# Tile 0's adjacency moves from behind the fourth chunk of x to behind the second in the load queue

## The chip, the cores and the metric

The kernel runs on one core of one Trainium2 chip. The time is the device time in microseconds of one execution on that core; the figure compared is the median of several executions. PE is TensorE, DVE is VectorE, ACT is ScalarE, POOL is GpSimd, SP is SyncE, which here only issues transfers.

## What is computed

N = 4096 rows of D = 256 values, and an adjacency matrix of 4096 x 4096. A normalised graph layer comes first, a layer of eight experts with two active ones for each row after it:

```python
def _L0_gnn_ref(cur, incidence_m):
    mask = incidence_m > 0
    head = jax.lax.stop_gradient(mask.astype(incidence_m.dtype))
    head = head / jnp.maximum(jnp.sqrt(jnp.sum(head * head, axis=-1, keepdims=True)), EPS)
    inc = incidence_m + head
    edge_fea = inc @ cur
    edge_degree = jnp.sum(inc, axis=-1, keepdims=True)
    return edge_fea / edge_degree
...
x = x + _L0_gnn_ref(_layernorm(x, axis=-1), adj)
x = x + _L0_ffn_ref(_layernorm(x, axis=-1)[None], router_w, router_b, w1, b1, w2, b2)[0]
```

`_L0_ffn_ref` computes a softmax over `x @ router_w + router_b`, takes the best two experts of each row, and adds their outputs `relu(x @ w1 + b1) @ w2 + b2`, weighted by the two shares.

## The kernel before

The program has a graph stage and an expert stage. Every engine has its own instruction stream, written out by hand, and executes it in that order; semaphores are the only tie between the streams.

**The normalised x.** x is loaded in 8 chunks of 512 rows (512 KB each, `load_x`, line 706; in a chunk each partition holds four rows of 1 KB). Chunks 0 to 3 go to a tile of their own, `x_in`. Chunks 4 to 7 go into the fourth slot of the adjacency ring, `adj_tiles`. For each chunk DVE takes mean and variance (`ln_stats`, lines 1110 and 1113), ACT the root of the variance (`ln_root`, line 886), DVE the scale (`ln_norm`, lines 1120 and 1122); the rows are normalised by ACT (three of each four, `ln_apply`, line 894) and DVE (the fourth, line 1125). ACT then rounds them to the high part (`ln_high`, line 900) and DVE makes the low part (`ln_low`, line 1130). Both parts, `cur`, stay on chip for all of the graph stage.

**The graph stage.** The adjacency comes in 32 tiles of 128 rows (2048 KB each, `load_adj`, line 713; a partition gets one row of 16 KB), in a ring of four slots. A tile is processed in four groups of 1024 columns: ACT counts the entries above zero (`count`, line 909) and takes the root of the count (line 915); DVE adds the mask, scaled by the inverse root, to the tile (`incidence`, line 1147); PE transposes it (`transposes`, line 1464); ACT and DVE split the transposed group into a high and a low part (`split_hi`, line 921, `split_lo`, line 1162); PE multiplies both with `cur` (`products`, lines 1479 and 1484). Beside this the expert weights are loaded and split.

**The opening.** For tile 0 the streams of ACT and DVE interleave the eight chunks with tile 0's adjacency in an order written out by hand. DVE's begins as follows; every call there waits for what it reads, and all behind it wait with it:

```python
ln_stats(0)
ln_stats(1)
ln_norm(0)
ln_stats(2)
ln_norm(1)
ln_stats(3)
ln_low(0)
ln_norm(2)
bias_squares()
ln_low(1)
ln_stats(4)
```

ACT's goes: root 0, root 1, apply 0, high 0, root 2, apply 1, root 3, high 1, apply 2, one small root for `b_norm` (line 1024), `count(0, 0, 0)`, high 2, the other three counts of tile 0, root 4, apply 3, and so on. PE's first work on the adjacency is `transposes(0, 0, 0)`.

**The load queue.** SP issues all of these loads, in the order of its program, with one semaphore for each chunk and one for each slot of the ring. Before the part shown below it issues nothing. After the adjacency tiles 1 and 2 it issues three small stores of constants and goes on with tile 3, whose slot holds chunks 4 to 7 until ACT's `ln_high(7)` is done. ACT issues three small loads of its own at the start: the router's weights (`rw`), the first biases (`b_rows`) and the router's bias `rb`, 32 bytes broadcast to 128 partitions (line 880).

Of the kernel before, what the change touches and what calls it, by code (L numbers as in the profile page):

```python
# [29 lines left out]
def is_static(v):  # L30
    return isinstance(v, int)


def wait(eng, semaphore, value):


    if is_static(value) and value <= 0:
        return
    eng.wait_ge(semaphore, value)


def gnn_moe_kernel(nc, x, adj, router_w, router_b, w1, b1, w2, b2, out):
    N, D = x.shape
    E, _, F = w1.shape
    DC = D // P
    JC = N // P
# [8 lines left out]
    with ctx:  # L55
# [149 lines left out]
        def x_chunk(c):  # L205

            if c < 4:
                return x_in[:, c, :, :]
            return adj_t[:, RING - 1, (c - 4) * XCH * D:(c - 3) * XCH * D].rearrange("p (k d) -> p k d", d=D)
# [100 lines left out]
        def expert_of(i):  # L310
            return (i + 1) % E if is_static(i) else i + 1
# [31 lines left out]
        def load_expert(sp, e):  # L343
            sp.dma_start(w_res[:, e, :, :, :].rearrange("p m h w -> p m (h w)"), w_hl[e].rearrange("m p h w -> p m (h w)")
                         ).then_inc(w_arrived[e % 2], 16)
# [6 lines left out]
        def take(sp, s, r, rows_of):  # L352
            if not is_static(s) or XS <= s < FULL_TILES + 4:
                sp.wait_ge(product1, (s - 3) * (FC // 2))
                sp.sem_inc(sp_waited, 1)
                sp.wait_ge(scattered, (s - 3) * 32)
                sp.sem_inc(sp_waited, 1)
            row = sp.value_load(rows_of[0:1, bass.ds(s, 1)], min_val=0, max_val=TABLE_END)
            for h in range(2):
                sp.dma_start_transpose(x_t[:, r, :, h * P:(h + 1) * P], xs[bass.ds(row + h * P, P), 0:D].bitcast(F16)  # L360
                                       ).then_inc(x_landed[r], 16)
            sp.dma_start(meta[:, r, :, :], xs[bass.ds(row, TT), D:D + 2 + E].rearrange("(h p) c -> p h c", p=P)  # L362
                         ).then_inc(meta_landed[r], 16)
# [325 lines left out]
        def tiles_looped(eng, step, first, last):  # L689


            for i in range(first):
                for u in range(4):
                    step(4 * i + u, u, i)
            with eng.Fori(first, NT // 4 - last) as i:
                for u in range(4):
                    step(i * 4 + u, u, i)
            for i in range(NT // 4 - last, NT // 4):
                for u in range(4):
                    step(4 * i + u, u, i)  # L700

        @block.sync
        def _(sp):

            def load_x(c):
                sp.dma_start(x_chunk(c), x[c * XCH * P:(c + 1) * XCH * P, :].rearrange("(t p) d -> p t d", p=P)
                             ).then_inc(x_loaded[c], 16)

            def load_adj(t, u):
                wait(sp, transposed, GROUPS * (t - RING) + GROUPS)  # L710
                if is_static(t) and t == RING - 1:
                    sp.wait_ge(cur_hi_ready, NT // XCH)
                sp.dma_start(adj_t[:, u, :], adj[bass.ds(t * P, P), :]).then_inc(adj_loaded[u], 16)

            def load_res(t, u):
                wait(sp, part_x_ready, t - 1)
                sp.dma_start(x_res[:, u % 2, :], x[bass.ds(t * P, P), :]).then_inc(res_loaded[u % 2], 16)

            def load_weights(e, which):
                n = e * 2 + which  # L720
                if is_static(n) and n == 0:
                    sp.wait_ge(cur_ready, NT // XCH)
                wait(sp, w_parted, (n - 2) * 2 + 2)
                x_e = expert_of(e)
                src = (w1[bass.ds(x_e, 1), :, :].rearrange("o (c p) f -> p (o c) f", p=P) if which == 0 else
                       w2[bass.ds(x_e, 1), :, :].rearrange("o (c p) d -> p (o c) d", p=P))
                sp.dma_start(w_in[:, which, :].rearrange("p (c f) -> p c f", c=DC if which == 0 else FC), src
                             ).then_inc(w_loaded[which], 16)

            def store_weights(e, which):  # L730
                sp.wait_ge(w_parted, (e * 2 + which) * 2 + 2)
                sp.dma_start(w_hl[bass.ds(expert_of(e), 1), which, :, :, :].rearrange("o p h w -> p (o h) w"), w_parts[:]
                             ).then_inc(w_stored, 16)

            def load_batch(i):

                for b in range(2):
                    sp.wait_ge(xhl_stored[b], i * 32)
                    sp.sem_inc(sp_waited, 1)
                if not is_static(i) or i >= 2:  # L740
                    sp.wait_ge(row_scattered, (i - 1) * 128)
                    sp.sem_inc(sp_waited, 1)
                if is_static(i) and i == 1:
                    sp.wait_ge(ids_stored, 16)
                sp.dma_start(pay[:, :, 0:D + 1], xtab[bass.ds((i - 1) * (BT * P), BT * P), 0:D + 1].rearrange("(t p) d -> p t d", p=P)
                             ).then_inc(pay_loaded, 16)

            def step(t, u, i):
                if not is_static(t) or t + 3 < NT:
                    load_adj(t + 3, (u + 3) % 4)  # L750
                load_res(t, u)

                if u % 2 == 0:
                    if not is_static(i) or i >= 1:
                        store_weights(i - 1, u // 2)
                    load_weights(i, u // 2)
                if u == 3 and (not is_static(i) or i >= 1):
                    load_batch(i)
                if is_static(t) and t >= NT - 2:
                    if t == NT - 1:  # L760
                        sp.wait_ge(full_routed, 1)
                        sp.wait_ge(row_scattered, (NT // 4 - 2) * 128)
                        sp.wait_ge(inc_ready, GROUPS * t)
                        for s in range(2):
                            take(sp, s, s, full_row)
                    sp.wait_ge(w_stored, 16 * 2 * (t - NT + 3))
                    sp.wait_ge(transposed, GROUPS * t)
                    load_expert(sp, t - NT + 3)

            for c in range(NT // XCH):  # L770
                load_x(c)
                if c == 3:
                    load_adj(0, 0)
            load_adj(1, 1)
            load_adj(2, 2)
            sp.wait_ge(constants_set, 11)
            sp.dma_start(out[N:PADS, :].rearrange("(h p) d -> p h d", p=P), pad_rows[:, :, 0:D].bitcast(F32)).then_inc(pads_cleared, 16)
            sp.dma_start(xs[TABLE_END:TABLE_END + TT, :].rearrange("(h p) c -> p h c", p=P), pad_rows[:]).then_inc(pads_written, 16)
            sp.dma_start(xtab[:, D:D + 2].rearrange("(t p) o -> p t o", p=P), tok_ids[:]).then_inc(ids_stored, 16)
            tiles_looped(sp, step, 2, 1)  # L780
            sp_experts(sp)
# [813 lines left out]
```

## Time and profile before

| | |
|---|---|
| median of three executions | 927.05 us |
| lowest and highest | 926.09 and 927.71 us |
| the profiled execution: its time | 927.78 us |
| its span, first to last instruction | 925.9 us |
| mean granted TensorE clock | 0.992 of full speed |
| busy share of PE, DVE, ACT, POOL | 95%, 70%, 67%, 25% |

The span is what the profile's timeline covers; the rest of the profiled execution's time lies before and after it. The busy shares are means over stages that differ much, so the stages have to be read one by one. A time to landing is counted from the start of the issue to the completion of the transfer. In the table of waits a wait stands under what came last.

### The profile page before, as it was taken

The page shows a single profiled execution, that of the slowest core. Times are in us where ns is not written, and L with a number is a line of the kernel's source. Part 1 is how long each engine was busy: PE and PEld are TensorE (multiplying, and loading weights), DVE is VectorE, ACT ScalarE, POOL GpSimd, SP SyncE. Part 2 cuts the span into 40 slices and gives each one's busy share as a digit, 9 for nine tenths or more (in the row PEclk, how much of TensorE's full clock was granted, in tenths as well). Part 3 has the DMA queues.
Part 4 walks back from the last instruction along what each step waited for, and adds up shares of the span by engine and source line. Part 5 has one row for each costly group of instructions (what it writes and reads, how often), then busy time and mean ns, then how long its engine had stood idle before and what let it go on. Part 6 is the DMA issues. An engine that isn't in the chain of part 4 may idle for free.

```text
span 925.9 us, 22646 instructions
## 1 busy us (share of the span) xinstructions
PE 879.9 (95%) x6795; PEld 787.4 (85%) x6796; DVE 644.7 (70%) x1437; ACT 621.9 (67%) x1097; POOL 230.1 (25%) x189
## 2 busy tenths in 40 slices
PE   0799999999999999999999989999999999999994
PEld 0689899989899999898999878888888888888884
DVE  7978889889898898898989835554444444444442
ACT  6978777877786778677867584555665556655561
POOL 1000000412212304122123143643322233222332
PEclk9999999999999999999999999999999999999998
DMA  8684666586667765866656898355333333333362
GB/s 334 208 324 155 260 242 267 201 307 247 259 218 283 264 266 199 313 241 261 217 199 232 209 269 323 56 128 104 53 52 54 54 47 52 51 51 54 49 78 29
DMA packets 114205, 166.88 MB, mean 180 GB/s; under 512 B 62752, under 2 KB 102240, under 8 KB 106336
## 3 DMA queue, kind: packets, MB, share of 16 engines
q1 hardware_dynamic: 91568, 139.81, 44.6%
q0 software_dynamic: 13440, 18.36, 11.9%
q10 hardware_dynamic: 9136, 7.91, 2.6%
q8 instruction: 36, 0.59, 0.3%
q14 instruction: 25, 0.20, 0.1%
HBM read 112.13 MB, written 43.70 MB: 168 GB/s over the span
## 4 chain that ended last, share of the span: by engine, by line
PE 86%; SPq 4%; DVE 3%; DMA 2%; issue 2%; ACT 1%; POOL 0%; DVEq 0%; POOLq 0%; ACTq 0%
PE acc_ps L1479 23%; PE y_ps L548 19%; PE h_ps L529 18%; PE acc_ps L1484 12%; PE tr_ps L1464 11%; SPq L360 3%; PE lg_ps L1508 1%; DMA x_in<-in_x_dram 1%; ACT mask L909 1%; PE ep_ps L1499 1%; DVE cur L1130 1%; DMA expert_rows<-rows,slot_i 1%; SPq L362 1%; DVE inc_lo L1162 1%; DVE stats L1110 1%
## 5 line engine op out<-in xcount | busy, mean ns | idle before, releaser
L1479 PE MATMUL acc_ps<-cur,inc_hi 128*128 128x512 f32 x1024 | 367.5, 397 | 2.3 <-DVE inc_lo L1162 2.3
L1484 PE MATMUL acc_ps<-cur,inc_lo 128*128 128x256 f32 x1024 | 289.6, 288 | 0.5 <-DVE inc_lo L1162 0.4
L585 ACT ACTIVATE h_f<-h_ps,b_scaled,relu_scale 128x256 f32<-128x256 f32 x288 | 142.3, 560 | 152.7 <-PE h_ps L529 152.0
L1479 PEld LDWEIGHTS acc_ps<-cur,inc_hi 128*128 128x128 f32 x1024 | 192.4, 188 | 40.8 <-DVE inc_lo L1162 2.9
L921 ACT ACTIVATE inc_hi<-tr_ps 128x1024 fp32r<-128x1024 f32 x128 | 131.4, 1026 | 113.9 <-PE tr_ps L1464 113.2
L548 PE MATMUL y_ps<-w_resident,h_hl 128*128 x1728 | 197.0, 275 | 3.1 <-DVE xhl L641 3.1
L1484 PEld LDWEIGHTS acc_ps<-cur,inc_lo 128*128 128x128 f32 x1024 | 193.3, 189 | 2.5 <-DVE inc_lo L1162 1.0
L628 DVE TENSOR_TENSOR h_hl<-h_f,h_hl 128x1024 f16<-128x1024 f32 x72 | 88.1, 1225 | 153.6 <-ACT h_hl L594 153.6
L529 PE MATMUL h_ps<-x_t,w_resident 128*128 128x256 f16 x1728 | 194.5, 273 | 0.4 <-SPq L350 0.4
L548 PEld LDWEIGHTS y_ps<-w_resident,h_hl 128*128 128x128 f16 x1728 | 170.2, 99 | 24.3 <-issue 3.5
L1162 DVE TENSOR_TENSOR inc_lo<-tr_ps,inc_hi 128x1024 fp32r<-128x1024 f32 x128 | 155.9, 1218 | 48.2 <-ACT inc_hi L921 48.2
L529 PEld LDWEIGHTS h_ps<-x_t,w_resident 128*128 x1728 | 169.0, 98 | 20.3 <-issue 0.7
L1147 DVE SCALAR_TENSOR_TENSOR adj_tiles<-mask,rinv,adj_tiles 128x1024 f32<-128x1024 uint8 x128 | 163.5, 1278 | 0.0
L909 ACT ACTIVATE mask<-adj_tiles,mask_bias 128x1024 uint8<-128x1024 f32 x128 | 145.8, 1139 | 0.0
L1464 PE MATMUL tr_ps<-ident,adj_tiles 128*128 128x128 f32 x1024 | 134.3, 275 | 11.7 <-DVE adj_tiles L1147 11.7
L1464 PEld LDWEIGHTS tr_ps<-ident,adj_tiles 128*128 128x128 f32 x1024 | 120.7, 142 | 22.2 <-DVE adj_tiles L1147 12.5
L825 POOL TENSOR_TENSOR xhl<-tok,xhl 128x256 f16<-128x256 f32 x28 | 18.8, 672 | 389.8 <-ACT xhl L940 389.8
L675 POOL DMA_INDIRECT out_dram<-xhl,meta x36 | 59.2, 1645 | 123.7 <-DVE xhl L644 112.5
L675 POOL DMA_INDIRECT out_dram<-y_odd,meta x36 | 56.6, 1571 | 121.5 <-DVE y_odd L644 103.8
L836 POOL DMA_INDIRECT expert_rows<-rows,slot_i x56 | 77.9, 1391 | 18.1 <-issue 15.2
L594 ACT ACTIVATE h_hl<-h_f 128x1024 f16<-128x1024 f32 x72 | 76.1, 1056 | 2.3
L1216 DVE SCALAR_TENSOR_TENSOR w_parts<-w_in,w_scale,w_parts 128x1024 f16<-128x1024 f32 x28 | 35.7, 1276 | 0.0
(161 smaller groups left out, 542.3 us busy)
## 6 DMA issues: line engine op xcount, KB each, us to landing
adj_tiles<-in_adj_dram SPq DMA_DIRECT2D x32, 2048.0 KB, 8.0
w_in<-in_L_ffn_w_dram SPq DMA_DIRECT2D x16, 1024.0 KB, 8.3
split_weights<-w_parts SPq DMA_DIRECT2D x14, 1024.0 KB, 5.8
w_resident<-split_weights SPq DMA_DIRECT2D x7, 2048.0 KB, 11.0
tok<-in_x_dram SPq DMA_DIRECT2D x32, 128.0 KB, 7.8
out_dram<-tok ACTq DMA_DIRECT2D x32, 128.0 KB, 1.8
rows<-token_inputs SPq DMA_DIRECT2D x7, 514.0 KB, 8.1
token_inputs<-xhl ACTq DMA_DIRECT2D x28, 128.0 KB, 1.9
```

Of the source, the lines that this page charges most:

```text
L529: m = nc.tensor.matmul(o, w_res[:, bass.ds(e, 1), 0, wh, c * F + f * P:c * F + (f + 1) * P].rearrange("p o f -> p (o f)"), x_t[:, r, xh * ...
L548: m = nc.tensor.matmul(y_ps[:, half, u, :], h_hl[u][:, hh, f, half * P:(half + 1) * P], w_res[:, bass.ds(e, 1), 1, wh, f * D:(f + 1) * D]. ...
L585: nc.scalar.activation(h_f[:, f, :], h_ps[:, f, :], ACT.Relu, bias=b1s[:, bass.ds(e, 1), f], scale=ch[:, bass.ds(e, 1)]).then_inc(relu_rea ...
L628: V.tensor_tensor(h_hl[u][:, 1, fs, :], h_f[:, fs, :], h_hl[u][:, 0, fs, :], ALU.subtract).then_inc(h_lo_ready, 1)
L675: nc.gpsimd.indirect_dma_start(out[:, :], bass.IndirectOffsetOnAxis(ap=meta[:, r, half, 0:1], axis=0), y[u][:, half, :], None, compute_op= ...
L909: nc.scalar.activation(mask[:, u % 2, cols], adj_t[:, u % 4, cols], ACT.Sign, bias=mask_bias[:, 0:1], scale=MASK_SCALE, accum_out=cnt4[:, ...
L921: nc.scalar.activation(inc_hi[:, g % 2, :], tr_ps[:, g % 2, :], ACT.Copy).then_inc(hi_ready, 1)
L1147: nc.vector.scalar_tensor_tensor(a, mask[:, u % 2, g * GW:(g + 1) * GW], rinv[:, u % 2:u % 2 + 1], a, ALU.mult, ALU.add, accum_out=deg4[:, ...
L1162: nc.vector.tensor_tensor(inc_lo[:, g % 2, :], tr_ps[:, g % 2, :], inc_hi[:, g % 2, :].bitcast(F32), ALU.subtract).then_inc(lo_ready, 1)
L1464: m = nc.tensor.transpose(tr_ps[:, g % 2, j * P:(j + 1) * P], adj_t[:, u % 4, (g * GJ + j) * P:(g * GJ + j + 1) * P], ident[:])
L1479: return nc.tensor.matmul(acc, inc_hi[:, g % 2, j * P:(j + 1) * P], cur[:, jc, :, :].rearrange("p h d -> p (h d)"), start=(jc == 0), stop= ...
L1484: return nc.tensor.matmul(acc[:, 0:D], inc_lo[:, g % 2, j * P:(j + 1) * P], cur[:, jc, 0, :], start=False, stop=False)
```

## The change

In SP's stream the request for tile 0's adjacency is made after chunk 1 of x instead of after chunk 3. All the rest stays: the streams of the other engines, the semaphores, the buffers and the bytes.

```diff
             for c in range(NT // XCH):
                 load_x(c)
-                if c == 3:
+                if c == 1:
                     load_adj(0, 0)
             load_adj(1, 1)
             load_adj(2, 2)
```

The order in the queue before is x0, x1, x2, x3, adjacency 0, x4, x5, x6, x7, adjacency 1, adjacency 2; after it is x0, x1, adjacency 0, x2, x3, x4 and so on.

## Rows read from the trace of the kernel before

**Rows 1.** The page: span, and the chain that ended last, by engine.

```profile
span 925.9 us, 22646 instructions
...
PE 86%; SPq 4%; DVE 3%; DMA 2%; issue 2%; ACT 1%; POOL 0%; DVEq 0%; POOLq 0%; ACTq 0%
```

**Rows 2.** Busy us (x instructions) of PE, PEld, DVE, ACT, POOL by stretch, clock, DMA, GB/s.

```profile
9.00:44.00 35.00, 15.32 (x83) 12.84 (x84) 33.79 (x95) 33.41 (x59) 0.00 (x0) 1.00 0.81 279
...
50.00:150.00 100.00, 99.50 (x657) 89.16 (x658) 85.44 (x178) 77.91 (x137) 4.05 (x6) 1.00 0.63 235
...
300.00:500.00 200.00, 200.00 (x1350) 180.16 (x1349) 178.91 (x400) 153.53 (x266) 47.27 (x40) 1.00 0.64 235
```

**Rows 3.** The chain that ended last, in order of time: start us, us, what.

```profile
1.84 7.25 DMA x_in<-in_x_dram
...
9.12 1.42 DVE stats L1110 x4
```

**Rows 4.** Waits of DVE, 4 to 44 us: us in total, times, longest.

```profile
DVE stats L1110 <- DMA x_in<-in_x_dram: 4.0, 2, 3.7
```

**Rows 5.** Timeline of DVE: start us, us, engine, line, operation, and in brackets idle before.

```profile
8.44 0.41 DVE L1125 TENSOR_SCALAR cur_f<-x_in,mom,rstd 128x256 f32<-128x256 f32 x1
9.12 1.41 DVE L1110 BATCH_NORM_STATS2 stats<-x_in 128x6 f32<-128x256 f32 x4 [0.28 <-DMA x_in<-in_x_dram]
...
11.44 1.40 DVE L1110 BATCH_NORM_STATS2 stats<-x_in 128x6 f32<-128x256 f32 x4
...
13.16 1.19 DVE L1130 TENSOR_TENSOR cur<-cur_f,cur 128x1024 fp32r<-128x1024 f32 x1
...
16.86 1.40 DVE L1110 BATCH_NORM_STATS2 stats<-adj_tiles 128x6 f32<-128x256 f32 x4
```

**Rows 6.** Timeline of SP's issues: chunks 1, 2, 3, adjacency 0, chunk 4.

```profile
1.30 0.50 SPq L706 DMA_DIRECT2D x_in<-in_x_dram  x1
1.84 0.50 SPq L706 DMA_DIRECT2D x_in<-in_x_dram  x1
2.39 0.51 SPq L706 DMA_DIRECT2D x_in<-in_x_dram  x1
2.94 0.59 SPq L713 DMA_DIRECT2D adj_tiles<-in_adj_dram  x1
3.57 0.48 SPq L706 DMA_DIRECT2D adj_tiles<-in_x_dram  x1
```

**Rows 7.** The same five, asked one by one: KB, us from issue to landing.

```profile
x_in<-in_x_dram SPq DMA_DIRECT2D x1, 512.0 KB, 5.0
...
x_in<-in_x_dram SPq DMA_DIRECT2D x1, 512.0 KB, 7.2
...
x_in<-in_x_dram SPq DMA_DIRECT2D x1, 512.0 KB, 8.1
...
adj_tiles<-in_adj_dram SPq DMA_DIRECT2D x1, 2048.0 KB, 12.4
...
adj_tiles<-in_x_dram SPq DMA_DIRECT2D x1, 512.0 KB, 13.1
```

**Rows 8.** Two single microseconds, columns as in rows 2 (last: GB/s).

```profile
7.00:8.00 1.00, 0.00 (x0) 0.00 (x0) 0.97 (x5) 0.00 (x0) 0.00 (x0) 1.00 0.51 140
...
12.00:13.00 1.00, 0.00 (x0) 0.00 (x0) 0.96 (x5) 0.89 (x2) 0.00 (x0) 1.00 1.03 442
```

**Rows 9.** DMA queue of ACT, 6 to 8.6 us: packets, MB, share.

```profile
q10 hardware_dynamic: 143, 0.00, 2.7%
```

**Rows 10.** Timeline of ACT around its first count, and PE's first transposes.

```profile
14.87 1.58 ACT L894 ACTIVATE cur_f<-x_in,nmr,rstd 128x256 f32<-128x256 f32 x3 [0.35 <-DVE nmr L1122]
...
16.56 0.18 ACT L1024 ACTIVATE b_norm<-lg_ps 128x8 f32<-128x8 f32 x1
...
16.63 1.14 ACT L909 ACTIVATE mask<-adj_tiles,mask_bias 128x1024 uint8<-128x1024 f32 x1
...
26.28 1.97 PE L1464 MATMUL tr_ps<-ident,adj_tiles 128*128 128x128 f32 x8 [9.76 <-DVE adj_tiles L1147]
```

## The prediction

> **What bounds the kernel now.** I began with the page's chain that ended last, to see which engine carries the time: TensorE holds 86% of it, of a span of 925.9 us [rows 1]. An edit to the loads of the first microseconds is therefore felt only if it moves the moment from which TensorE runs without gaps. The busy times by stage show that moment [rows 2]: from 9 to 44 us PE is busy 15.3 of 35 us, while DVE is busy 33.8 and ACT 33.4 of 35; from 50 to 150 us PE is busy 99.5 of 100, and from 300 to 500 us all of 200. So the opening, up to about 44 us, runs at the pace of DVE and ACT, and what follows at that of PE. A microsecond lost in the opening can't be earned back while PE has no idle time to give.
>
> Next the chain in order of time, near the start [rows 3]: it goes through the transfer of an x chunk, from 1.84 to 9.09 us, and then straight into DVE's statistics at 9.12. By its issue at 1.84 that is chunk 2. In the table of waits DVE waits in the opening for nothing but this kind of transfer, twice, 4.0 us in total, 3.7 of them for the first chunk [rows 4]. DVE's own timeline shows why chunk 2 matters [rows 5]: the last operation of `ln_norm(0)` at 8.44, the statistics of chunk 2 at 9.12 after an idle of only 0.28 us, those of chunk 3 at 11.44, `ln_low(0)` at 13.16, and those of chunk 4 at 16.86. These are written in one fixed order, and DVE executes in that order.
>
> The last view is the queue. I asked for SyncE's issues [rows 6] and their times to landing [rows 7] one at a time, and added them up. Chunk 1 lands at 1.30 + 5.0 = 6.3, chunk 2 at 1.84 + 7.2 = 9.0, chunk 3 at 2.39 + 8.1 = 10.5, tile 0's adjacency at 2.94 + 12.4 = 15.3, chunk 4 at 3.57 + 13.1 = 16.7 us. They land in the order of issue, and the distances fit the sizes: 1.5 us for the 512 KB of chunk 3, 4.8 to 4.85 us for the 2048 KB of adjacency, 1.3 us for chunk 4 behind it. The odd one is chunk 2: 2.7 us for 512 KB. The rate shows the reason for its size [rows 8]: 140 GB/s from 7 to 8 us, against 442 from 12 to 13. In the stretch from 6 to 8.6 us the queue that ACT issues to (q10) moved 143 small packets among those of x [rows 9]. The only ACT transfer then left is the broadcast of `rb`.
>
> **What the change does to the queue.** No instruction is added or removed: one issue by SyncE of a 2 MB transfer moves ahead of two issues of 512 KB. SyncE spends 0.5 us on a chunk and 0.59 on the adjacency [rows 6], so chunks 2 and 3 are issued 0.6 us later, at about 2.4 and 3.0. They land at 9.0 and 10.5 before, so this is hidden by the transfers ahead of them. POOL issues no transfer here, and what SyncE issues after chunk 3 keeps its place and the bytes ahead of it.
>
> What is on the path is the landing. The adjacency takes the place right behind chunk 1, and chunk 2 waits for all of it:
> - adjacency: 6.3 + 4.85 = 11.15 us (before 15.3)
> - chunk 2: 1.4 us more, the middle of the 1.5 and 1.3 us of chunks 3 and 4, so 12.55 us (before 9.0)
> - chunk 3: 13.95 us (before 10.5).
>
> To this comes the slow stretch. It cost chunk 2 2.7 - 1.4 = 1.3 us. If ACT's small packets cost the queue the same whatever runs beside them, the adjacency takes it over: 12.45, and chunk 2 lands at 13.85. If they hide beside the adjacency's long rows (16 KB contiguous in each partition, against 1 KB rows of x), nothing is added. No row of before shows small packets beside adjacency, so both are bounds: chunk 2 is late by 12.55 - 9.05 = 3.5 us, or by 13.85 - 9.05 = 4.8 us. I take the middle, 4.2, as neither row is nearer. The Trainium skill, "DMA: Bandwidth & Descriptors", section "Queues, rings and completion order", says that an engine takes turns between queues packet by packet; with a long packet in each turn that speaks for the lower bound, and no row here shows it.
>
> A second rule of that page would make the price higher, so it is weighed here. The row is 2048 KB in 4.85 us [rows 6, 7], which is 432 GB/s, and 442 in one microsecond [rows 8]. Section "Specifications" of the same page of the Trainium skill gives about 358 GB/s as the limit of HBM for a core. By that the adjacency would need 5.9 us and a chunk 1.5, and chunk 2 would be late by 4.6 to 5.9 us. The trace disagrees, and the measured rate decides.
>
> **What DVE and ACT make of it.** The shift enters at the statistics of chunk 2. Behind them on DVE stand `ln_norm(1)`, the statistics of chunk 3, `ln_low(0)`, `ln_norm(2)` and all the rest. Only `ln_stats(1)` and `ln_norm(0)` are done while it waits, and they were done by 8.84 before too. Nothing ready can be taken out of turn: `ln_low(0)` (1.2 us) could run, but stands behind chunk 3. Chunk 3, at L + 1.4 for a chunk 2 at L, is there before DVE asks for it (11.44 - 9.12 = 2.3 us after the statistics of chunk 2 begin) [rows 5]. Then comes chunk 4, landing at 16.7 as before or up to 1.3 earlier, asked for at 16.86 + 4.2 = 21: no new wait.
>
> What could the earlier adjacency give back? ACT's first `count` is its consumer. ACT runs the third operation of `ln_apply(2)` up to 16.45, then `b_norm` at 16.56, then the count at 16.63 [rows 10]. The adjacency had been there since 15.3: no wait to remove, and ACT's work ahead of the count hangs on chunk 2 by `ln_norm(2)`. The count moves with the delay, to about 20.8. So the gain is nothing. The cover is 1.3 us (16.63 - 15.3); were it gone, each microsecond beyond it would be worth one.
>
> The gaps of DVE that could absorb something are 35 - 33.8 = 1.2 us from 9 to 44 us [rows 2], in pieces of a few tenths where it awaits ACT's result of its own input. They move with it, and I count nothing for them. Later loads wait by program for consumed tiles, and follow the shift too. PE takes it over at about 44 us and keeps it.
>
> Sum: 925.9 + 4.2 = 930.1 us of span. The profiled execution took 927.78, so 1.9 us lie around the span: 932.0. It was 0.7 above the median of the runs, and against that median: 927.05 + 4.2 = 931.2 us.
>
> **The rivals.**
> - *The transfers share the engines instead of queueing* (a smaller loss). With equal bytes for the adjacency and chunks 2 and 3, chunk 2 needs 3 x 1.4 = 4.2 us after 6.3, so 10.5, or 11.8 with the slow stretch: 1.5 to 2.8 us late, 928.5 to 929.9. Against it: chunk 4, issued 0.6 us behind the adjacency, landed 1.3 us after it and not before [rows 6, 7].
> - *The loss is taken up later, or the x chunks pass the adjacency* (no change, about 927). For it: PE's 19.7 idle microseconds from 9 to 44 us. Against it: they are waits for DVE and ACT, which have 1.2 and 1.6 us left. Even all of DVE's 1.2 would leave 3.0 us, 930.0. It would have to be over 2.3 of 4.2 us to come under 0.2%.
> - *The memory limit or slower transitions* (a larger loss): 4.6 to 5.9 us, 931.7 to 933.0. Against it: the measured 4.85 us.
> - *Faster.* The place is ACT's first count. If the adjacency landed late in executions without a profile, that count would wait there, and the change would remove the wait. The price is one for one, but chunk 2's delay is paid all the same: it decides only if the adjacency came over 4.2 us after 16.63, at 20.8, and to be 0.2% faster at 22.7, 7.4 us later than the trace shows. With 24.7 the time would be 923. The profiled execution lies within 0.1% of the median, so such a difference is improbable.
>
> **How the numbers follow.** What a measurement of this kernel can tell from no change is about 0.2%, 1.9 us. The delay of 3.5 to 4.8 us carried to the end: 0.82. Sharing: 0.06, half of it under the bound. No change: 0.05. A larger loss: 0.05. Faster: 0.02. Slower is then 0.82 + 0.05 + 0.03 = 0.90, within the bound 0.03 + 0.05 = 0.08, faster 0.02. The likeliest case spans 930.5 to 931.9; with 0.8 us for the spread of the runs shown (926.09 to 927.71), and half of each neighbouring case, the range is 929.4 to 933.2.
>
> **What would show it.** In the profile after: the adjacency lands at 11 to 12.5 us, chunk 2 at 12.5 to 13.9; DVE idles 3.8 to 5.1 us before the statistics of chunk 2 and nowhere else anew; ACT's first count starts near 20.8; PE's first transpose of adjacency near 30.5 instead of 26.28 [rows 10]; the busy sums of all engines stay. The prediction is wrong if chunk 2 lands before 11 us (queue not in order), or if PE's first full stretch begins less than 2 us later than before although the statistics of chunk 2 are 4 us late (delay absorbed), or if something behind chunk 3 is newly waited for.

## The result, and the profile after

The changed kernel takes 930.35 us (median of 17 executions, 927.67 to 932.98), the kernel before 926.41 us (17, 923.50 to 927.71): ratio 1.0044, 95% interval 1.0034 to 1.0054, that is 3.1 to 5.0 us slower. Forecast were 931.2 us and a loss of 4.2 us. The 927.05 us that the forecast starts from is the median of the first three of the 17 executions of the kernel before.

The profiled execution of the changed kernel took 929.22 us, with a span of 927.3 us, only 1.4 us more than before. The pair of profiles thus shows less than a third of the delay that the opening shows, and the difference has to be found stage by stage.

First the queue. Chunk 1 is issued at 1.30 us as before. SP's issues of adjacency 0, chunks 2 and 3 in the changed kernel, and below them the times to landing of chunk 1 and these three (answers to [rows 6, 7]):

```profile
1.84 0.50 SPq L713 DMA_DIRECT2D adj_tiles<-in_adj_dram  x1
2.38 0.43 SPq L706 DMA_DIRECT2D x_in<-in_x_dram  x1
2.86 0.56 SPq L706 DMA_DIRECT2D x_in<-in_x_dram  x1
```

```profile
x_in<-in_x_dram SPq DMA_DIRECT2D x1, 512.0 KB, 4.9
...
adj_tiles<-in_adj_dram SPq DMA_DIRECT2D x1, 2048.0 KB, 10.3
...
x_in<-in_x_dram SPq DMA_DIRECT2D x1, 512.0 KB, 11.4
...
x_in<-in_x_dram SPq DMA_DIRECT2D x1, 512.0 KB, 12.3
```

The sums are 6.2, 12.1, 13.8 and 15.2 us: in order of issue, the adjacency at 12.1 in place of 15.3, chunk 2 at 13.8 in place of 9.0, chunk 3 at 15.2 in place of 10.5. Next DVE's timeline (answers to [rows 5]):

```profile
8.43 0.41 DVE L1125 TENSOR_SCALAR cur_f<-x_in,mom,rstd 128x256 f32<-128x256 f32 x1
13.86 1.41 DVE L1110 BATCH_NORM_STATS2 stats<-x_in 128x6 f32<-128x256 f32 x4 [5.02 <-DMA x_in<-in_x_dram]
...
16.17 1.40 DVE L1110 BATCH_NORM_STATS2 stats<-x_in 128x6 f32<-128x256 f32 x4
...
21.60 1.40 DVE L1110 BATCH_NORM_STATS2 stats<-adj_tiles 128x6 f32<-128x256 f32 x4
```

One new wait of 5.02 us in place of 0.28, and from there each operation stands 4.74 us later than before: 13.86 against 9.12, 16.17 against 11.44 (4.73), 21.60 against 16.86. ACT and PE follow (answers to [rows 10]):

```profile
21.37 1.14 ACT L909 ACTIVATE mask<-adj_tiles,mask_bias 128x1024 uint8<-128x1024 f32 x1
...
31.01 1.97 PE L1464 MATMUL tr_ps<-ident,adj_tiles 128*128 128x128 f32 x8 [9.75 <-DVE adj_tiles L1147]
```

The first count starts 4.74 us later, 9.3 us after its data landed, and PE's first transposes 4.73 us later. The delay holds to the end of the graph stage: the last product there starts at 527.8 us before and 532.5 after, 4.7 later. The first expert product starts at 528.6 and 533.1, 4.5 later. The last expert product with `w2` starts at 913.2 and 914.6, only 1.4 later. What happened between is seen at the first expert tiles. Timeline of PE, first the kernel before, then the changed one:

```profile
545.16 5.40 PE L529 MATMUL h_ps<-x_t,w_resident 128*128 128x256 f16 x48
...
554.01 8.06 PE L548 MATMUL y_ps<-w_resident,h_hl 128*128 x48 [3.11 <-DVE xhl L641]
```

```profile
549.60 5.40 PE L529 MATMUL h_ps<-x_t,w_resident 128*128 128x256 f16 x48
558.05 5.41 PE L548 MATMUL y_ps<-w_resident,h_hl 128*128 x48 [2.70 <-DVE xhl L641]
```

The same 48 matmuls took 8.06 us before and 5.41 after: 2.65 us. The busy times by stretch show why; the figure behind the five counts is the granted clock. The first fence is the kernel before, the second the changed one:

```profile
552.00:554.00 2.00, 0.00 (x0) 0.00 (x0) 0.70 (x2) 1.97 (x5) 0.00 (x0) 0.66 0.99 410
554.00:556.00 2.00, 1.99 (x10) 1.44 (x11) 1.63 (x7) 0.66 (x2) 0.98 (x1) 0.50 1.02 434
```

```profile
558.50:560.50 2.00, 2.00 (x21) 1.80 (x19) 1.63 (x6) 0.61 (x2) 1.44 (x1) 1.00 1.01 426
```

Before, the clock stood at 0.50, the level of 1.2 GHz, behind a wait of TensorE; after, it stayed at 1.00. Both profiles have the wait, and both for the same reason: DVE's first combine of an expert tile waits for `b2`, which SP asks for late. DVE's rows, the kernel before, then the changed one:

```profile
553.27 0.48 DVE L641 SCALAR_TENSOR_TENSOR xhl<-y_ps,out_scale,b_all 128x256 f32<-128x256 f32 x1 [4.50 <-DMA b_all<-in_L_ffn_b_dram]
```

```profile
557.31 0.48 DVE L641 SCALAR_TENSOR_TENSOR xhl<-y_ps,out_scale,b_all 128x256 f32<-128x256 f32 x1 [4.10 <-DMA b_all<-in_L_ffn_b_dram]
```

So of 4.74 us, 0.3 went between the graph stage and the second products, 0.4 at the wait for `b2`, and 2.65 in a fall of the clock that one of the two profiled executions happened to have; 1.4 are left at the end. Whether it falls varies between executions, so the pair of profiles can't price the change. The medians of many executions can, within their interval.

### The profile page after: what moved, and what is told of

It reads as the page before. It is cut to its first block, busy times and chain, and to the rows that moved or that the text cites. A ratio compares the mean times of both kernels' runs of the same rounds, so it can differ in the third digit from the quotient of the medians.

```text
span 927.3 us, 22646 instructions
## 1 busy us (share of the span) xinstructions
PE 879.0 (95%) x6795; PEld 787.7 (85%) x6796; DVE 645.2 (70%) x1437; ACT 622.1 (67%) x1097; POOL 228.0 (25%) x189
## 4 chain that ended last, share of the span: by engine, by line
PE 87%; SPq 4%; DMA 3%; DVE 2%; issue 2%; ACT 1%; POOL 0%; DVEq 0%; POOLq 0%; ACTq 0%
PE acc_ps L1479 24%; PE y_ps L548 19%; PE h_ps L529 18%; PE acc_ps L1484 13%; PE tr_ps L1464 11%; SPq L360 3%; DMA x_in<-in_x_dram 1%; PE lg_ps L1508 1%; PE ep_ps L1499 1%; DMA expert_rows<-rows,slot_i 1%; ACT mask L909 1%; SPq L362 1%; DMA b_all<-in_L_ffn_b_dram 1%; SPq L358 0%; DVE stats L1110 0%
## 5 line engine op out<-in xcount | busy, mean ns | idle before, releaser
L548 PE MATMUL y_ps<-w_resident,h_hl 128*128 x1728 | 194.4, 273 | 2.7 <-DVE xhl L641 2.7
L836 POOL DMA_INDIRECT expert_rows<-rows,slot_i x56 | 77.7, 1387 | 18.1 <-issue 15.2
```

Of the source, the lines that this page charges most:

```text
L548: m = nc.tensor.matmul(y_ps[:, half, u, :], h_hl[u][:, hh, f, half * P:(half + 1) * P], w_res[:, bass.ds(e, 1), 1, wh, f * D:(f + 1) * D]. ...
```

## The experiments

Each kernel was timed together with the kernel before on the same chip: e1 to e4 on one, e5 to e8 on a second, e9 and e10 on a third. The kernel before read 925.71, 926.58 and 925.75 us there, so times of different chips are compared through it, or not at all. Where the opening is told of, I take the start of DVE's first `degree` (line 1153), behind the last split of tile 0: 43.68 us before, 48.41 after.

**The place in the queue.** Four kernels differ from the kernel before in one number:

```diff
-                if c == 3:
+                if c == 0:        # e1; e2: 2; e3: 7; e4: 4
                     load_adj(0, 0)
```

> Tile 0's adjacency is asked for behind chunk 0. Theory (the queue delivers in order, and what DVE then misses is carried to the end one for one): chunk 1 lands 4.85 us (the adjacency) to 6.2 us (with the cost of ACT's small packets, 1.3 us) after its 6.3, at 11.2 to 12.5 us; DVE asked for it at 6.48, so statistics 1 start 4.7 to 6.0 us late; chunk 2 lands 1.4 us later and is asked for later than that, so nothing is added. Time: before plus 4.7 to 6.0, less the fraction of a microsecond to 1 us that the stage change at 550 us gave back in the runs of the change, so +4 to +6. Rival (transfers share the engines by bytes): chunk 1 lands with two transfers in flight beside the adjacency, 1.5 to 2.8 us late, +1 to +2.5.

Measured: 932.74 us against 925.71, ratio 1.0078 (1.0060 to 1.0095). Order and direction hold. The medians are 7.0 us apart (5.6 to 8.8 by the interval), more than the +4 to +6 expected, and the opening ends at 50.44, 6.76 us late. The rival's +1 to +2.5 is out. DVE's row shows the wait:

```profile
13.57 1.41 DVE L1110 BATCH_NORM_STATS2 stats<-x_in 128x6 f32<-128x256 f32 x4 [6.78 <-DMA x_in<-in_x_dram]
```

The adjacency landed at 1.30 + 9.2 = 10.5 us, 5.6 behind chunk 0, and chunk 1 at 1.84 + 11.7 = 13.5, 3.0 behind the adjacency. These are 0.8 and 1.6 us more than 4.85 and 1.4: the queue lost 2.4 us here and not the 1.3 that I had allowed.

> The adjacency is asked for behind chunk 2. Theory: chunk 2 lands at 9.0 as before, chunk 3 at 9.0 + 4.8 + 1.4 = 15.3 us in place of 10.5; DVE asks for it at 11.44, so its statistics start 3.9 us late and the end comes 3.3 to 3.9 us later than before. That is less than in the changed kernel by just what DVE does between asking for chunk 2 and chunk 3 less 1.4 us. Rival (the price is the number of chunks put behind, two in the change and one here): half of the changed kernel's loss, +2.0.

Measured: 930.27 us against 925.71, ratio 1.0051 (1.0032 to 1.0070). The opening's end is 3.96 us late (47.64), DVE waits as said:

```profile
15.37 1.40 DVE L1110 BATCH_NORM_STATS2 stats<-x_in 128x6 f32<-128x256 f32 x4 [3.87 <-DMA x_in<-in_x_dram]
```

The median's 4.6 us lies above the 3.3 to 3.9 expected, but the interval (3.0 to 6.5 us) holds both. It does not hold the rival's 2.0. The price does not go by the number of chunks put behind, but by when the next chunk is asked for.

> The adjacency is asked for behind all eight chunks. Theory: it lands where chunk 7 and the adjacency together did before, at about 21.0 us, and ACT's first count asks for it at 16.63: ACT stands for 4.3 us, and DVE's low part of chunk 2, which hangs on ACT's rounding behind that count, has 0.3 us to spare, so the end comes 3.3 to 4.1 us later than before. This is the mirror of the change: x early is of no use either once the adjacency is late. Rival (ACT has slack in the opening and catches up): under +1.5.

Measured: 928.68 us against 925.71, ratio 1.0037 (1.0019 to 1.0054), 3.4 us by the ratio and 3.0 by the medians. The chunks are in time and ACT waits for the adjacency:

```profile
21.50 1.15 ACT L909 ACTIVATE mask<-adj_tiles,mask_bias 128x1024 uint8<-128x1024 f32 x1 [4.72 <-DMA adj_tiles<-in_adj_dram]
```

The opening ends 4.87 us late (48.55), more than the 3.3 to 4.1 expected. The loss of the whole kernel, 1.8 to 5.0 us by the interval, holds what I had said and leaves the rival's +1.5 out: ACT's slack does not catch it up.

> The adjacency is asked for behind chunk 4. Theory: it lands at 15.3 + 1.4 = 16.7 us, ACT asks for it at 16.63, so at most 0.1 us is lost; chunk 4 lands at 12 in place of 16.7 and DVE asks for it at 16.86, so nothing is gained. Time: before within 0.2%, more exactly -0.2 to +0.3 us. Rival (chunk 4 landing at 16.7, 0.16 us before it is asked for, is late in many executions): faster by up to 1 us.

Measured: 926.50 us against 925.71, ratio 1.0002 (0.9986 to 1.0018): no difference, as expected. The adjacency lands at 3.80 + 12.9 = 16.7 us, chunk 4 at 2.94 + 8.9 = 11.8, and the first count starts at 16.80. In its profile neither DVE nor ACT waits for a transfer after chunk 0. The places behind chunks 3 and 4 are the flat bottom; every other place tried costs microseconds.

Each single execution also has a mean granted clock, and that tightens these four figures. The 67 executions of the kernel before on the three chips fall in groups by it: 21 with a mean clock of 0.995 or 0.996 average 924.1 us, 35 with 0.993 or 0.994 average 926.4, and 11 with 0.992 average 928.1. A median therefore also depends on how many executions of each group it holds: on the chip of e1 to e4 the kernel before had 10 of 22 in the first group, e1 only 1 of 6. Within the second group alone (8 executions of the kernel before, average 926.6) e1 is 6.1 us slower (5 executions), e2 3.6 (4), e3 4.2 (5) and e4 0.1 (7), against delays of their openings of 6.76, 3.96, 4.87 and 0.18. So the excess of e1 and e2 over what was expected is for the most part this mixture. The grouping was made after the fact and the groups are small.

**Where the missing part went.** `b2` is asked for ahead of the four `take`s that stood before it in SP's stream, in the kernel before (e5) and in the changed one (e6):

```diff
             sp.wait_ge(multiplied, GROUPS * NT)
+            sp.wait_ge(w_stored, 16 * 2 * (E - 1))
+            sp.dma_start(b2_all[:]..., b2...).then_inc(b2_loaded, 16)
             for s in range(4, XS):
                 take(sp, s, s, full_row)
-            sp.wait_ge(w_stored, 16 * 2 * (E - 1))
-            sp.dma_start(b2_all[:]..., b2...).then_inc(b2_loaded, 16)
```

> The kernel before, with SyncE's load of b2 issued ahead of the four takes (transposed loads of expert tiles 4 to 7) that stood before it, right after the wait for the last product of the graph stage. Nothing else is moved. In the profiles the first combine of an expert tile waited for b2 until 553.3 us (before) and 557.3 us (after the change), TensorE stood 3.1 and 2.7 us on that, and only before its granted clock fell to half behind the wait, so that 48 matmuls took 8.06 us in place of 5.41. Theory: this place is where part of the change's 4.7 us went, and why single executions differ by 2 to 3 us. With b2 early DVE's wait of 4.5 us, TensorE's of 3.1 us and the fall of the clock are gone: faster than before by 3 to 5.5 us. Rival (what TensorE waits for there is the data of the next expert tiles, and the later takes cost what b2 gained): no difference, or slower by 0.5 us.

Measured: 921.84 us against 926.58, ratio 0.9953 (0.9935 to 0.9970): 4.4 us faster by the ratio's middle, 4.7 by the medians. SP asks for `b2` at 529.2 us, and PE passes the place without a wait:

```profile
545.25 5.40 PE L529 MATMUL h_ps<-x_t,w_resident 128*128 128x256 f16 x48
550.86 5.40 PE L548 MATMUL y_ps<-w_resident,h_hl 128*128 x48
```

The spread tells as much: 7 executions lie between 921.11 and 922.19 us, those of the kernel before on the same chip between 922.87 and 929.03. Most of the scatter of the kernel before comes from this place. Of the 35 executions of kernels with `b2` early (e5, e6, e9, e10), 33 have a mean clock of 0.995 or more, of the kernel before 21 of 67. No edit separates the wait from the fall of the clock; the 7 executions of the kernel before on this chip with 0.995 or more average 924.0 us, so an estimate is that about 2 us of the gain are the wait and the rest the fall. The rival, that nothing is gained, is out.

> The changed kernel with the same move of the load of b2. Theory: with the wait at the stage change gone in both, nothing absorbs the opening's delay any more, and this kernel is slower than the kernel before with b2 early by the whole 4.7 us of the opening (4.5 to 4.9), with less spread than the 3.9 us between the kernels before and after. Against the kernel before it comes out between -1 and +2 us. Rival (the missing 0.8 us were noise, or were lost elsewhere): the distance to the kernel before with b2 early is again 3.9 us or less.

Measured: 926.14 us (925.77 to 927.00, 12 executions), ratio to the kernel before 1.0004 (0.9991 to 1.0017). The distance to the kernel before with `b2` early is 926.14 - 921.84 = 4.3 us, between my 4.5 to 4.9 and the rival's 3.9. Drawing the executions anew at random gives 3.9 to 4.9, so the times alone don't decide between the two. In the two profiles the opening ends 4.77 us apart (43.62 and 48.39), the first expert product starts 4.1 apart (528.7 and 532.8), and the last ones keep that (907.4 and 911.4, 4.0). So 0.7 us is given back between the last graph product and the first expert product. The wait that shrinks is on SP's release of the expert weights, in the table of waits of PE from 520 us on, kernel before with `b2` early:

```profile
PE h_ps L529 <- SPq L350: 0.6, 1, 0.6
```

In the changed kernel with `b2` early that table is empty. That SP's stream there arrives earlier relative to PE is what the rows show; why its transposed loads take a different time is not settled.

**The slow stretch of the queue.** ACT's load of `rb` is issued behind ACT's opening, in the kernel before (e7) and in the changed one (e8):

```diff
-            act.dma_start(rb[:], router_b...broadcast_to([P, E])).then_inc(consts_loaded, 16)
             act.wait_ge(eps_set, 5)
...
                     opening()
+                    act.dma_start(rb[:], router_b...broadcast_to([P, E])).then_inc(consts_loaded, 16)
                     return
```

> The kernel before, with ACT's load of the router's bias (32 bytes broadcast to 128 partitions) issued after ACT's opening instead of at its start. Theory: the slow stretch of the queue at 6 to 8.6 us is this load's small packets; without it the rate stays near 400 GB/s, chunk 2 lands at about 7.7 and chunk 3 at 9.1, DVE loses its idle of 0.28 us before the statistics of chunk 2, and all later transfers land 1.3 us earlier, which nobody waits for: -0.3 us, within 0.2%. Rival (the stretch has another cause, such as the issues of SyncE): chunk 2 lands at 9.0 as before.

Measured: 925.60 us against 926.58, ratio 0.9992 (0.9978 to 1.0006), no difference that shows. But the stretch is gone; the row for 7 to 8 us, 388 GB/s where it was 140 [rows 8]:

```profile
7.00:8.00 1.00, 0.00 (x0) 0.00 (x0) 0.96 (x4) 0.00 (x0) 0.00 (x0) 1.00 1.10 388
```

Chunk 2 lands at 1.84 + 5.8 = 7.6 and chunk 3 at 9.0 us, and the opening ends at 43.39, 0.29 us earlier. The cause of the stretch is shown: it is `rb`. What it costs the kernel before is 0.29 us by the two profiles; the times, between 2.0 us faster and 0.6 slower, can't bound it.

> The changed kernel with the same move of ACT's small load. Theory: the adjacency lands at 6.3 + 4.85 = 11.1 in place of 12.1 us and chunk 2 at 12.5 in place of 13.8, so DVE's statistics of chunk 2 start 3.4 us later than before the change and not 4.7: faster than the changed kernel by 1.3 us, before plus 2.5 to 3.4 us. This is the lower bound of my range for the delay of chunk 2. Rival (long rows hide the small packets, and the 13.8 us are the adjacency's own): chunk 2 still lands at 13.8 and the time is that of the changed kernel, before plus 3.9.

Measured: 929.10 us against 926.58, ratio 1.0029 (1.0015 to 1.0042), so 2.7 us by the ratio and 1.25 below the 930.35 of the changed kernel (timed on another occasion). The adjacency lands at 1.85 + 9.2 = 11.05 us, and the statistics of chunk 2 start at 12.38:

```profile
12.38 1.41 DVE L1110 BATCH_NORM_STATS2 stats<-x_in 128x6 f32<-128x256 f32 x4 [3.56 <-DMA x_in<-in_x_dram]
```

That is 3.26 us later than before and 1.48 earlier than in the changed kernel. The long rows do not hide the small packets: beside them the rate of the changed kernel sinks to 279 GB/s from 8 to 9 us, where e8 has 442. The rival is out.

**Can the two be joined, and can the early adjacency be used?**

> The kernel before with both moves: b2 loaded ahead of the four takes, and ACT's small broadcast load after ACT's opening. Theory: the two gains add up, 4.7 us from b2 and 0.3 us from the opening (end of the opening 43.68 to 43.39 us in the profile with the broadcast moved alone): before minus 5.0, about 921.5 us, with a spread near 1 us. Rival (the 0.3 us are lost at the stage change, where TensorE waits for SyncE's release of the expert weights): the time of the kernel with b2 early alone, 921.8.

Its edits are those of e5 and e7 together. Measured: 922.21 us against 925.75, ratio 0.9965 (0.9952 to 0.9979). e5 had 0.9953 (0.9935 to 0.9970) on another chip, so no difference from e5 shows. Its profiled execution got chunk 0 later (DVE starts at 5.12 us, not 4.74), and its opening ends at 43.69. A gain of 0.3 us is of the size of that variation, and was not found. Which of e5 and e9 is the faster is open.

```diff
 # e10, on top of the changed kernel with b2 early; ACT:
                 ln_high(0)
+                count(0, 0, 0)
+                count(0, 0, 1)
                 ln_root(2)
...
-                count(0, 0, 0)
                 ln_high(2)
-                count(0, 0, 1)
 # DVE:
+                ln_low(0)
                 ln_stats(2)
                 ln_norm(1)
                 ln_stats(3)
-                ln_low(0)
```

> The changed kernel with b2 early, and the order of ACT and DVE fitted to the early adjacency: ACT does two of tile 0's four counts while it waits for chunk 2 (the adjacency lands at 12.1, chunk 2 at 13.8 us), DVE does the low part of chunk 0 (1.13 us) before it asks for chunk 2. Theory: DVE is what the opening hangs on, so only its 1.13 us count, and ACT's two counts (2.3 us) only shorten a queue that was not the bound: the opening ends 1.1 us earlier than in the changed kernel, 925.0 us against 926.1 with b2 early alone, still 3 us behind the kernel before with b2 early (921.8). Rival (ACT is the bound of the opening): 2.3 to 3.4 us earlier, 922.7 to 923.8. Other rival (the early adjacency is fully used once the order fits): 921.8 or less.

Measured: 925.12 us, ratio to the kernel before 0.9998 (0.9989 to 1.0007), 1.0 us below the 926.14 of e6, as the theory had it. But e6 was timed on another chip, where the kernel before was 0.8 us slower, so the profiles are the better witness: the opening ends at 47.02, 1.37 before that of e6, and the last expert products with `w2` start 0.7 us earlier (910.7 against 911.4). ACT's first count now starts at 12.62 us, 8.7 earlier than in e6 (21.32). The piece that DVE does earlier takes 1.2 us and so accounts for nearly all of the 1.37; 2.3 us or more, the sign that ACT is the bound, did not come, and neither did the 921.8 us or less of a fully used early adjacency. No run moves the one without the other. DVE's piece, the low part of chunk 0, does not read the adjacency, so nothing here shows a use for the early adjacency itself.

## Why the prediction was right, and where its terms were off

**What bounds the opening** held. The new wait stands where forecast, nowhere else in the opening, and everything behind it moved by one and the same amount on DVE, ACT and PE.

**The queue in order** held, and so did the sizes: the sharing rival would have landed chunk 2 at 10.5 to 11.8 us, and it landed at 13.8. The limit of about 358 GB/s for a core, which the prediction had from the Trainium skill, "DMA: Bandwidth & Descriptors", section "Specifications", does not hold for this transfer, with one core running: in e8, without the small packets, the adjacency took 11.05 - 6.2 = 4.85 us, 432 GB/s.

**The slow stretch** was the first term off. I had taken the middle, 4.2 us, between a stretch that travels (4.8) and one that vanishes (3.5). It travels: 4.74. Without the small load chunk 2 lands 1.4 us earlier in both kernels (7.6 against 9.0 in e7, 12.4 against 13.8 in e8), and DVE's statistics of it start 1.48 us earlier in e8. That the long packets of the adjacency would hide the small ones was wrong. I had leaned on the turns between queues in the Trainium skill, "DMA: Bandwidth & Descriptors", section "Queues, rings and completion order". The trace agrees with the turns: in the changed kernel 22 packets of SP's queue and 22 of ACT's passed from 7 to 8 us, 17 and 18 from 8 to 9. What failed was my step from them to the price, that a small packet's turn costs next to nothing beside a long one. An estimate from these runs: 1.4 us of 16 engines for about 144 packets is 0.16 us of one engine for each, beside rows of 1 KB and of 16 KB alike.

**"PE takes it over at about 44 us and keeps it"** was the second. It held over the graph stage, to 530 us (4.7 us). It failed at the change to the expert stage, which I had not read. TensorE waits there for two things that it does not pace alone, SP's release of the weights and `b2`. With `b2` early in both kernels 4.3 us of 4.8 arrive at the end, and without it 3.9. The 3.9 by itself could still be the whole 4.74, its interval is 3.1 to 5.0; that a part is given back at the stage change rests on the marks in the profiles (0.3 us in the pair above, 0.7 in e5 and e6).

**That the number came so near** is partly luck. The delay was 0.5 us larger than forecast, about 0.8 less of it arrived, and the base, a median of three executions, lay 0.64 us above that of 17. With the right delay alone the forecast would have been 931.8, against 930.35 measured.

**Nothing gained by the early adjacency** held: the count started 9.3 us after the landing, and in e10, where it started 0.8 us after ACT began to wait for it, the opening gained hardly more than the piece moved on DVE.

**The faster rival** needed an adjacency that comes over 7 us late in the kernel before. The result rules that out: the change brings the adjacency 3.2 us earlier, and the kernel is 3.1 to 5.0 us slower. e4, where it comes 1.4 us later than in the kernel before, agrees, but its interval of -1.3 to +1.7 us would not exclude it alone.

## What to carry to other kernels

In one queue in order of issue, a transfer is worth its place only until its consumer asks. So write down for each transfer when it lands and when it is asked for: here chunk 2 had -0.3 us of slack and the adjacency 1.3, and the change gave 4.8 us of the queue from the one to the other. A delay in a stage that is bound elsewhere passes through, but follow it past the next stage change before summing: a wait on a late small load can take some of it, and such a wait, with the fall of the clock behind it, can be worth more than the delay (here `b2`, 4.4 us for moving one issue). Where single executions scatter by 6 us and the medians differ by 4, don't take the difference of two profiles' spans for the price.

## What the runs showed that I had not expected

A broadcast of 32 bytes to 128 partitions, 4 KB in all, slows the loads beside it: from 6 to 8 us beside rows of 1 KB to 136 and 140 GB/s, where e7 has 385 and 388, and from 7 to 11 us beside rows of 16 KB to 361, 279, 328 and 312, where e8 has 426, 442, 426 and 288 (its adjacency ends at 11.05). Its total cost to the queue was 1.4 to 1.5 us in either case. In e1, where the adjacency follows chunk 0, adjacency and chunk 1 together took 2.4 us more than undisturbed. There `rb` landed at 12.5 us, beside chunk 1, and `b_rows` at 9.4, beside the adjacency; how much each adds was not tried.

The clock fell to 0.50 behind TensorE's wait for `b2` in five of the eight profiles that have this wait, and cost 1.67 us (48 matmuls in 7.08 us) or 2.65 us (8.06). The length of the wait does not decide it: it fell after waits of 2.47 us (e2), 2.61 (e7), 2.69 (e3), 3.09 (e4) and 3.11 (before), and stayed up after 2.70 (after), 2.92 (e8) and 2.99 (e1). What decides it was not settled. In the profiles of the four kernels with `b2` early the wait was gone, and the clock stayed up.
